# Streaming 34 instead of 102 columns in the value products of a gated cross-attention layer

**Trace summary.** One profiled execution on the slowest core, in us unless ns is written; L12 is line 12 of the kernel. 1 busy time (PEld: TensorE's weight loads), 2 busy tenths in 40 slices (PEclk: granted clock), 3 DMA queues, 4 the chain that ended last, 5 costly groups with the idle time before them and its releaser, 6 DMA issues. The chain is left out here.

```text
span 562.3 us, 13329 instructions
## 1 busy us (share of the span) xinstructions
PE 534.9 (95%) x4568; PEld 453.4 (81%) x4568; DVE 419.8 (75%) x934; ACT 342.3 (61%) x562; POOL 251.8 (45%) x354
## 2 busy tenths in 40 slices
PE   3499999999999999999999999999999999999994
PEld 2378888787888888888878887888888789999993
DVE  5947878787777777787878777777777378888885
ACT  2438576676657574756657675748574666666651
POOL 4521435261616253452617161634146276666633
PEclk9769999999999999999999999999999999999998
DMA  5110101010101101010101011000000001111111
GB/s 149 51 47 2 48 2 48 2 49 0 47 8 39 45 1 47 0 47 0 47 0 47 0 47 35 11 0 0 1 1 2 1 19 40 38 37 37 37 38 58
DMA packets 36874, 15.85 MB, mean 28 GB/s; under 512 B 11184, under 2 KB 36720, under 8 KB 36848
## 3 DMA queue, kind: packets, MB, share of 16 engines
q1 hardware_dynamic: 35008, 15.21, 9.5%
q10 hardware_dynamic: 1840, 0.30, 0.3%
HBM read 11.31 MB, written 4.19 MB: 28 GB/s over the span
## 5 line engine op out<-in xcount | busy, mean ns | idle before, releaser
L460 ACT ACTIVATE prob_pair<-ps_t,exp_sb 128x512 f32<-128x512 f32 x128 | 99.5, 777 | 95.1 <-PE ps_t L936 95.1
L945 PE MATMUL ps_o<-v_b,prob_pair 128*128 128x102 f32 x1024 | 128.1, 272 | 0.0
L681 DVE TENSOR_REDUCE nmax<-ps_s 128x8 f32<-128x512 f32 x128 | 83.9, 685 | 58.6 <-PE ps_s L910 57.6
L945 PEld LDWEIGHTS ps_o<-v_b,prob_pair 128*128 128x128 f32 x1024 | 121.9, 191 | 1.3
L320 POOL TENSOR_TENSOR X<-X,attn 128x256 f32 (+1 forms) x32 | 23.4, 732 | 190.6 <-DVE attn L703 190.6
L932 PE MATMUL ps_t<-q_hi,k_hi 128*128 128x256 f32 x256 | 95.8, 374 | 1.1 <-DVE nmaxT L691 1.1
L933 PE MATMUL ps_t<-q_hi,k_lo 128*128 128x256 f32 x256 | 72.8, 284 | 0.0
L934 PE MATMUL ps_t<-q_lo,k_hi 128*128 128x256 f32 x256 | 72.3, 282 | 0.0
L936 PE MATMUL ps_t<-nmaxT,pick 64*128 64x256 bf16 x256 | 72.1, 282 | 0.0
L932 PEld LDWEIGHTS ps_t<-q_hi,k_hi 128*128 128x128 f32 x256 | 48.4, 189 | 25.2 <-issue 2.5
L835 DVE TENSOR_REDUCE sq_sum<-prob_pair 128x512 f32<-128x2048 f32 x16 | 60.2, 3762 | 1.8 <-ACT prob_pair L541 1.8
(11 more groups left out here) (132 smaller groups left out, 914.2 us busy)
## 6 DMA issues: line engine op xcount, KB each, us to landing
X<-in_x SPq DMA_DIRECT2D x16, 256.0 KB, 2.8
ctx_in<-in_ctx SPq DMA_DIRECT2D x16, 256.0 KB, 3.0
out<-ctx_in SPq DMA_DIRECT2D x16, 256.0 KB, 2.2
mask_rep<-in_mask_BxS_ik SPq DMA_DIRECT2D x32, 64.0 KB, 2.9
wu_in<-in_L_ffn_w_up SPq DMA_DIRECT2D x1, 256.0 KB, 7.9
wd_in<-in_L_ffn_w_down SPq DMA_DIRECT2D x1, 256.0 KB, 8.6
w_in<-in_L_xattn_Wq ACTq DMA_DIRECT2D x1, 64.0 KB, 3.3
w_in<-in_L_xattn_Wk ACTq DMA_DIRECT2D x1, 64.0 KB, 3.1
```

Of the source, the lines that this page charges most:

```text
L460: act.activation(prob[pair][:, 4 * t:4 * t + 4, :].rearrange("p a n -> p (a n)"), ps_t[:, 512 * t:512 * t + 512], ACT.Exp, scale=cols[:, 0 ...
L681: dve.tensor_reduce(nmax[:, :, a, :], ps_s[:, 512 * (a % 2):512 * (a % 2) + 512].rearrange("p (h b s) -> p h b s", h=2, b=UB), AX.X, ALU.m ...
L945: last = pe.matmul(ps_o[:, P * n:P * n + 2 * VW], prob[pair][:, n, :], v_b[parity][:, unit * UP + pair, :, VC * n:VC * n + VW], start=True ...
```

**Old kernel.**

- time, median of 3 runs: 565.98 us (563.99 to 566.24)
- profiled execution: span: 562.3 us
- PE (TensorE matmul) busy: 534.9 us, 95%
- PEld (TensorE weight load) busy: 453.4 us, 81%
- DVE (VectorE) busy: 419.8 us, 75%
- ACT (ScalarE) busy: 342.3 us, 61%
- POOL (GpSimd) busy: 251.8 us, 45%
- value products (L945), PE: 1024 records, 128.1 us, mean 272 ns
- value products (L945), PEld: 1024 records, 121.9 us, mean 191 ns
- copies out of PSUM (L471), ACT: 128 records, 31.2 us, mean 268 ns

**Computes.**

```python
def xattn(query, key, value, mask):              # query = layernorm(x), key = value = ctx
    q, k, v = (split_heads(t @ W.T + b) for t, W, b in ...)   # 16 heads of 8
    score = einsum('bhqd,bhkd->bhqk', q, k) + where(mask == 0, NEG, 0)
    ratio = softmax(score, axis=-1)
    return merge_heads(einsum('bhqk,bhkd->bhqd', ratio, v))
x = x + tanh(g_xattn) * xattn(layernorm(x), ctx, ctx, mask)
h = gelu(ternary_linear(layernorm(x), w_up))      # ternary_linear divides by the row's RMS
x = x + tanh(g_ffn) * ternary_linear(h, w_down)
```

**Patch.** The number of streamed columns per batch falls from three blocks of 17 to one, and the two blocks of padding at the end of each row of `v_b` go, so a row of it is 136 wide instead of 170. Everything that reads `VW` and `VB_W` follows: the products stream 34 columns, which now stand side by side in PSUM, ScalarE reads them there, and the fill of `v_b` at the start covers the smaller buffer.

```diff
     VC = 2 * D + 1
-    VW = 3 * VC
-    VB_W = (HP + 2) * VC
+    VW = VC
+    VB_W = HP * VC
```

**Estimate beforehand.** TensorE was taken to bound the kernel from 60 to 400 us. Unchanged load pace gave nothing; earlier burst ends and smaller start-up buffer fills gave 0 to 2 us together: 565 us expected, range 561 to 568 us.

**Effect.** Slower: a run takes 6.4% more time than it did.

With 34 streamed columns the kernel takes 602.88 us (median of 4 runs, 596.38 to 609.13) against 564.99 us before (4 runs, 563.76 to 566.24): 1.064 times as long, 95% interval 1.0578 to 1.0703. The profiled execution is that slowest one, with a span of 606.9 us. The four follow their mean granted clock: 0.893, 0.900, 0.907 and 0.916 in the executions of 609.13, 604.01, 601.75 and 596.38 us; before, the profiled execution had 0.980.

A forecast was written before the change was run, and what follows sets the result against it.

The forecast's parts named there:

- That TensorE bounds this stage: From 60 to 400 us, TensorE is busy 340.00 of 340 us at clock 1.00; no other engine passes 261 us.
- That the weight load sets the pace of a value product: Value products: loads start 0.111 us apart whatever streams, so 34 columns instead of 102 take nothing from the pace.
- The rival by which the time ended faster: Value products paced 0.101 us apart like the 1-column matmuls, saving 10 us: 556 us; chance of faster 0.22.
- the silent one behind the sum: Value products, unstated: with the 1024 loads unchanged, only their pace sets the time, at a clock staying 1.00.
- the lower clock: TensorE granted 0.79 for a tenth of the 340 us: 9 us more, 575 us; chance of slower 0.09.
- The observation that carried the forecast: Load spacing in value products, down projection and sum of squares: the same pace from 1 column to 128, 0.111 to 0.112 us.
- That the sum of squares streams one column at full clock: Sum of squares: eight loads with 1 streamed column start 0.112 us apart, taken as evidence that the load sets the pace.

**Why the prediction missed.**

The forecast was 565 us, no change; measured was 602.88 us against 564.99.

**The main cause of the measured outcome is TensorE's clock.** TensorE works through 16 groups, each in two units. With 34 columns behind each weight load, the granted clock falls to half at or right behind the value products of a group's second unit, which stand densely: 13 times in the profiled execution, 109 us in all. A set of four score records takes 1.26 us there instead of 0.76, so 0.40 of that time is lost: by estimate 43 us of the 44.6 between the profiled executions. That it is the streamed columns, and not the layout, is shown from both sides: with the changed layout and each 34 columns streamed three times over the kernel took 564.53 us (0.9996 of before, interval 0.9981 to 1.0012), and with the old layout and 34 columns 606.15 us (one run).

**That TensorE bounds this stage** held: it is busy for 340 of 340 us from 60 to 400 us in both traces.

**That the weight load sets the pace of a value product, so that fewer columns gain nothing,** held: 16 loads take 1.86 us before and after, one every (1.86 - 0.19) / 15 = 0.111 us at full clock. The Trainium skill (TensorE: Matmul & The Clock Gate, LDWEIGHTS) gives a load its columns divided by 1.2 in ns, an estimate of 107 ns for 128 columns. The distance between loads in the trace agrees within 5%, while the record of one load lasts 0.19 us. The rival by which the time ended faster, a pace of 0.101 us and 556 us, did not come about.

**The step that failed** was the silent one behind the sum: that the time of the 1024 products depends only on their pace, at a clock that stays at 1.00. The prediction named the lower clock as its strongest rival, and gave it 9 us and a chance of 0.09 for all slower ends. Both were far too small: the 9 us stood against the 38 us by which the kernel became slower. The prediction took a tenth of the stretch at 0.79, and measured was a mean of 0.87 over all 340 us, made of stretches at 1.00 and at 0.50. The 0.79 of the start-up is such a mixture too (17 of 40 us at 0.50), and pricing by it hid that there are two levels. The observation that carried the forecast could have been a warning: if a load takes its 0.111 us whatever streams, 34 columns give the array a third of the streaming in the same time. That the streamed columns are what counts is known only from the runs. That the sum of squares streams one column at full clock proved only the pace; its eight records stand between matmuls of 512 and of 128 columns.

**What lowers the clock here,** where TensorE is busy without a break, is not idle time. TensorE waits no more than before, and in another order of the work that makes it wait up to 1.1 us in each group the clock stays at 1.00 as long as 102 columns are streamed (584.24 us); with 34 it falls in every group (649.44 us). A longer wait is another matter: in the start-up of the kernel before, the clock falls at 20.8 us, inside a wait of 3.8 us. The Trainium skill (TensorE: Matmul & The Clock Gate, Part 1) describes a gate that passes half or all of the clock's pulses by how busy the array has been; the traces agree, with 0.50 and 1.00 as the only levels in their clock records. Its advice against idle gaps between bursts of matmuls (Why this matters for your kernels) is kept here from 60 to 400 us, where TensorE is busy for 340 of 340 us, and the clock fell all the same.

**Where** is partly settled. Narrow products in the first unit alone cost 0.4% (565.73 us), in the second alone as much as in both (608.13 us). In the traces of the three kernels that are narrow in both units (the change itself, the one with the old layout, the one with the other order) all 40 falls between the start-up and the tail stand at or right behind the second unit's products, none at the first's. In the first unit's stretch eight records of 136 columns stand among the products and 64 records of projections just ahead of them, in the second's nothing of the kind. That either makes the difference is argued from the order of the work and was not tried by itself. Putting score matmuls between runs of eight narrow records did not keep the clock up, but it brought waits as well. Why the second unit's products pass without a fall in three of the 16 groups is open. So is whether the contents of the streamed columns matter (the repeated ones carried the same data), and how many columns are enough: only 34 and 102 were tried.

**What to carry to other kernels.**

Columns that are streamed in the shadow of a weight load were free in pace here, and can be worth keeping because they keep TensorE's clock up: before cutting them, find where such matmuls stand densely, and price the cut with the clock halved behind them, which here cost 0.40 of the time at half clock. Where the output must be narrow, a repeat with a stride of zero streams more columns without more data, and cost nothing here (564.53 us against 564.5). When a kernel is slower with the same records, waits and durations at full clock, look at the granted clock first, in windows of a few us.

**What the runs showed of the hardware.**

TensorE's granted clock fell from 1.00 to 0.50 without any idle time of the engine, in a stretch where 128x128 f32 loads follow each other every 0.111 us and 34 columns stream behind each. It came back after some 7 to 10 us (3 us once), in which query scores of 256 columns ran at half clock (1.26 us for four records instead of 0.76). Waits of up to 1.1 us in each group, with 102 columns streamed, did not lower it; in the start-up it fell inside a wait of 3.8 us.
